# Gate rows sent singly at first, picked a layer earlier, and weights moved later

## The edit

Three things change. The first pair of sent rows (experts 10 and 11) is sent as two transfers of one row, with a semaphore of its own for the first; the later pairs stay as they were. ROWS_AHEAD is 5 instead of 4: TensorE's first picked row follows the hidden layer of expert 9 instead of that of expert 10, and five picked rows instead of four precede the loop of outputs; VectorE does five of the stored multiplies ahead of its loop. The transfers of the second part of the rotation weights are issued after tick 5 of the first block, instead of at step 6 of the stage before the blocks. The freed semaphore name `gateT_hi` is replaced by a wait within VectorE's own chain.

```diff
-ROWS_AHEAD = 4
+ROWS_AHEAD = 5
...
             at = n % len(sent_room)
+            if e == STORED:
+                return sent_room[at][:, 0, :], (s["first_sent"], 16)
             return sent_room[at][:, (e - STORED) % SENT, :], (s_sent[at], 16 * (n // len(sent_room) + 1))
...
             for m in front_steps:
                 moves(m - LEAD)
-                if m == 6:
-                    own_weights(1)
                 if m == 10:
                     quad_rows(1)
...
                     moves(TICKS * q + n)
+                    if q == 0 and n == 5:
+                        own_weights(1)
...
+                if n == 0:
+                    eng.dma_start(sent_room[0][:, 0, :], spill_gate[e, :].partition_broadcast(P)).then_inc(s["first_sent"], 16)
+                    eng.dma_start(sent_room[0][:, 1, :], spill_gate[e + 1, :].partition_broadcast(P)).then_inc(s_sent[0], 16)
+                    continue
                 eng.dma_start(sent_room[at], spill_gate[e:e + SENT, :].partition_broadcast(P)).then_inc(s_sent[at], 16)
...
                 hidden(k)
-                if k == STORED:
+                row = k + ROWS_AHEAD - STORED - 4
+                if row == 0:
                     wait("pick_done", 1)
                     wait("gateT_done", 1)
-                if k >= STORED:
-                    gate_row(k - STORED)
+                if row >= 0:
+                    gate_row(row)
...
-            eng.tensor_copy(gateT[0:E], gate_rows).then_inc(s["gateT_hi"], 1)
-            wait("gateT_hi", 1)
+            chain(eng.tensor_copy(gateT[0:E], gate_rows))
```

More of the change, by code:

```diff
@@ L268, in build @@
                  "attnT_ps attnT_ready wo_ps src2_done bvar brstd z2_ready z2T_ps x2T_ready x2_hi_done "
-                 "x2_lo_done logit_ps esel_done dve_chain gate_ready gateT_ps gateT_hi gateT_done hid_ps "
+                 "x2_lo_done logit_ps esel_done dve_chain gate_ready gateT_ps first_sent gateT_done hid_ps "
                  "relu_done gsel_ps stored_gated fused_gated hid_hi_done hid_lo_done held_hi_done held_lo_done "
```

## The computation

```python
s = complex_attention(xn)            # one head of 128 complex channels
src = xn + rel_attention(ln1(xn))    # 16 heads of 8, relative positions
x2 = ln2(src)
sel = sigmoid(x2 @ sel_w)            # 32 experts
scores, idx = top_k(sel, 4)
gate = (one_hot(idx, 32) * scores[..., None]).sum(-2)
h = relu(einsum('bsd,edh->bseh', x2, keys))
moe = einsum('bseh,ehd,bse->bsd', h, values, gate)
out = x + s * silu(src + moe)
```

## Baseline

| | |
|---|---|
| time, median of 3 runs | 165.34 us (165.16 to 166.27) |
| profiled execution, its own time | 165.42 us |
| span of its slowest core | 163.6 us (162.0 to 163.6 over the cores) |
| PE busy | 155.6 us (95%) |
| DVE busy | 119.3 us (73%) |
| ACT busy | 102.8 us (63%) |
| POOL busy | 101.3 us (62%) |
| chain that ended last | PE 68%, DMA 14%, issue 8%, POOL 3%, DVE 3% |

### One profiled run, no edit

One profiled execution on the slowest core, in us unless ns is written; L12 is line 12 of the kernel. 1 busy time (PEld: TensorE's weight loads), 2 busy tenths in 40 slices (PEclk: granted clock), 3 DMA queues, 4 the chain that ended last, 5 costly groups with the idle time before them and its releaser, 6 DMA issues.

```text
span 163.6 us, 2451 instructions; the slowest of 8 cores (162.0 to 163.6 us)
## 1 busy us (share of the span) xinstructions
PE 155.6 (95%) x775; PEld 107.1 (65%) x775; DVE 119.3 (73%) x239; ACT 102.8 (63%) x197; POOL 101.3 (62%) x90
## 2 busy tenths in 40 slices
PE   5998999999999999999999999999998999999980
PEld 2356775775564747477455636987875888888970
DVE  3638999999596979789673872568587875699154
ACT  3076989989468776778585955617764491486021
POOL 5694778499679684799830330260069999997021
PEclk9999999999999999999999999999999999999997
DMA  4993451333130301213120234000047998000001
GB/s 126 244 276 131 129 156 35 85 128 95 63 120 20 98 0 33 87 30 104 53 92 1 83 115 129 2 0 2 20 115 264 298 400 318 14 4 0 0 0 66
DMA packets 7765, 16.10 MB, mean 98 GB/s; under 512 B 1156, under 2 KB 2632, under 8 KB 7752
## 3 DMA queue, kind: packets, MB, share of 16 engines
q1 hardware_dynamic: 7176, 14.76, 28.1%
q10 hardware_dynamic: 576, 1.18, 2.6%
HBM read 13.58 MB, written 0.85 MB: 88 GB/s over the span
## 4 chain that ended last, share of the span: by engine, by line
PE 68%; DMA 14%; issue 8%; POOL 3%; DVE 3%; ACT 2%; ACTq 1%; POOLq 0%; DVEq 0%; SPq 0%
PE ps_score L749 8%; PE ps_acc L763 7%; PE ps_score L750 7%; DMA tables_pack<-in_tables 7%; PE ps_guard L705 6%; PE ps_turn L705 4%; DMA k_b<-spill_gate 4%; PE ps_acc L970 3%; PE ps_acc L967 3%; PE ps_acc L968 3%; PE ps_guard L690 2%; PE ps_turn L690 2%; PE ps_turn L944 2%; PE ps_score L944 2%; PE ps_score L950 2%
## 5 line engine op out<-in xcount | busy, mean ns | idle before, releaser
L1089 DVE TENSOR_REDUCE rowmax<-ps_guard 128x1 f32<-128x512 f32 x34 | 22.7, 682 | 8.1 <-PE ps_guard L705 7.9
L1528 POOL TENSOR_TENSOR u_b<-rot_a,u_a 78x512 fp32r<-78x512 f32 x16 | 20.8, 1301 | 10.6 <-ACT u_a L1341 10.5
L1516 POOL TENSOR_TENSOR rot_a<-rot_a,rot_b 128x512 f32<-128x512 f32 x16 | 20.5, 1282 | 5.0 <-DVE rot_b L1085 4.8
L749 PE MATMUL ps_score<-u_a,k_a 128*128 128x512 f32 x56 | 23.0, 412 | 0.1
L750 PE MATMUL ps_score<-u_b,k_b 107*128 107x512 f32 x56 | 22.2, 396 | 0.0
L1582 POOL TENSOR_TENSOR u_b<-prob,u_a 128x512 fp32r<-128x512 f32 x12 | 15.2, 1296 | 10.0 <-ACT u_a L1467 9.8
L1089 DVE TENSOR_REDUCE rowmax<-ps_turn 128x1 f32<-128x512 f32 x30 | 19.9, 682 | 0.1
L1412 ACT ACTIVATE prob<-ps_score 128x512 f32<-128x512 f32 x28 | 16.5, 596 | 4.5 <-PE ps_score L750 4.0
L1412 ACT ACTIVATE over_vals<-ps_score 128x512 f32<-128x512 f32 x24 | 14.1, 594 | 7.2 <-PE ps_score L750 7.2
L763 PE MATMUL ps_acc<-prob,vhead 128*32 128x512 f32 x64 | 16.5, 604 | 0.0
L749 PEld LDWEIGHTS ps_score<-u_a,k_a 128*128 128x128 f32 x56 | 10.5, 188 | 6.6 <-issue 2.3
(11 more groups left out here) (270 smaller groups left out, 403.1 us busy)
## 6 DMA issues: line engine op xcount, KB each, us to landing
k_b<-spill_gate SPq DMA_DIRECT2D x6, 512.0 KB, 7.1
k_a<-spill_gate SPq DMA_DIRECT2D x5, 512.0 KB, 10.7
stage<-in_keys SPq DMA_DIRECT2D x8, 256.0 KB, 3.0
stage<-in_values SPq DMA_DIRECT2D x8, 256.0 KB, 3.1
u_b<-u_a SPq DMA_DIRECT2D x8, 112.0 KB
prob<-in_main SPq DMA_DIRECT2D x1, 643.0 KB, 11.0
tables_pack<-in_tables ACTq DMA_DIRECT2D x1, 512.0 KB, 10.7
spill_k<-u_b SPq DMA_DIRECT2D x2, 256.0 KB, 2.2
```

What stands on the lines that cost most here:

```text
L749: mm(o, k_a[:, slot(h), keys_at], u_a[:, slot(h), :], start=True, stop=False)
L1089: eng.tensor_reduce(rowmax[:, n // TICKS, n % TICKS:n % TICKS + 1], work["guard", n][0], X, ALU.max)\
L1516: eng.tensor_tensor(rot_a[:, h % 2, :], rot_a[:, h % 2, :], rot_b[:, h % 2, :], ALU.add)\
L1528: eng.tensor_tensor(u_b[0:D, slot(h), :], rot_a[0:D, h % 2, :], u_a[0:D, slot(h), :].bitcast(F32), ALU.subtract).then_inc(s["u_lo_done"], 1)
```

## On the chip

The edit hardly moved the run time (-0.38%).

Over 20 runs the changed kernel took 164.95 us in the median, the kernel before 165.55 us over 20 runs beside it; the ratio is 0.9962 with a 95% interval of 0.9950 to 0.9973. The gain is about 0.6 us. The prediction was 164.6 us after 165.34, a ratio of 0.9955.

A forecast was written before the change was run, and what follows sets the result against it. TensorE was taken to set the pace, with one hole from waiting for the first sent pair; 0.7 us of waiting plus 0.2 of moved row, less about 0.2, gave 164.6 us after 165.34, range 163.9 to 165.5.

The forecast's parts named there:

- the sum of 0.9 us: Whole change: 0.7 us of waiting plus 0.2 of moved row, 0.9 us at most, about 0.2 taken off for a late row.
- the 0.7 put down to waiting: Wait before expert 14's hidden layer: eviction near 123.6 instead of 124.38, hidden layer near 124.4 instead of 125.12, saving 0.7 us.
- the earlier picked row: TensorE's first picked row goes out about 117.35 instead of 118.03, after its gate table at 116.56; moved row counted as 0.2 us.
- The wait that bounds the stage: TensorE's one hole, 117.40 to 125.10 us: hidden layer waited 0.79 us for VectorE's eviction, which waited for the first sent pair.
- The wait of 1.04 us: Eleventh layer's eviction on VectorE waited 1.04 us for the first pair of sent gate rows, issued at 117.40, in place near 124.3.
- the first row comes alone, half the bytes, so I expect it near 123: First sent pair split: its first row was to land near 123 us, where the pair was in place near 124.3.
- the strongest way to slower: Extra transfer shares DMA engines: first row no earlier, second about 1 us later, layers wait, near 166.3 us; no separate chance given.
- one more picked row, 0.23 us: On TensorE, one more picked row was to fit ahead of the waiting hidden layer, 0.23 us.
- VectorE as the next limit: One more multiply of about 0.7 us precedes the eviction: eviction near 123.6 us, hidden layer near 124.4.
- The weights: Later rotation weight transfers should bring nothing: TensorE was busy 4.00 of 4.00 us from 22 to 26, where they were issued.

## Review

### Why the prediction was right in time and wrong in one part

**The outcome and its cause.** Forecast: 0.4% faster. Measured: ratio 0.9962 (0.9950 to 0.9973) in the first 20 runs, 0.9985 (0.9969 to 1.0001) in 12 later runs. The main cause is the picked gate row sent one hidden layer earlier. With this part alone the kernel took 164.78 us beside 165.18 before (ratio 0.9979, 0.9964 to 0.9993); with the first pair's split into two transfers alone it didn't get faster (1.0019, 0.9997 to 1.0041), nor with the weights moved alone (1.0000, 0.9988 to 1.0012); and the change without the split measured the same as the whole beside it (0.9986 and 0.9985, both intervals reaching 1). That the time came out so near the forecast is in part luck: of the sum of 0.9 us, the 0.7 put down to waiting, which the row sent singly was to save, didn't come from it, and the earlier picked row, put at 0.2, brought about 0.35.

**The wait that bounds the stage: right in place, too large in size.** The prediction read from the slowest core that the hidden layer of expert 14 waits for the eviction of expert 10, and that for the first sent pair. That held: with this pair no longer waited for in the kernel before, every core took 16.4 to 16.5 us from the start of expert 9's hidden layer to that of expert 20, where four had taken 16.6 to 17.5, and the time fell to 164.81 us (ratio 0.9980, 0.9967 to 0.9993). But taking the whole wait away is worth 0.33 us, not the 0.7 that the sum had for a part of it. The wait of 1.04 us was that of one core in one execution: its pair landed 7.61 us after expert 9's hidden layer began, later than on any other core of the three traces with the old order and the pair sent whole: of the kernel before, with the weights moved alone, and with the pair not waited for (24 cores, the next at 7.26). Where the trace of before showed no wait, on cores 0, 3, 5 and 7, there was none to gain.

**The step that failed: "the first row comes alone, half the bytes, so I expect it near 123", and the wait that this was to save.** In the changed kernel the first row did land at 122.9 to 123.6 us on the four cores where it took longest. But the split isn't what saved the wait: with the change less its split the whole pair landed at 122.3 to 123.4 us on four such cores, and with the split alone the time didn't fall. There, on the cores where it took longest, the first row came sooner than the pair of before, but only by 0.4 us (6.14 instead of 6.58 us after issue), and the second row came 0.9 us later than the pair had. The eviction of expert 11 wants it 1.2 us after that of expert 10, and waited 0.93 us for it on one core. What the first row gave, the second took. This is in part what the prediction named as the strongest way to slower ("the second about 1 us later"); as a rival for the whole change it didn't win, because the earlier picked row's gain stayed.

**The earlier picked row: right, and undersized in its role.** The prediction had it going out at 117.35 with nothing new waiting; it went out at 117.33 and waited for nothing. It also had one more picked row, 0.23 us, fit into the wait. That is seen on two cores on which the pair landed equally late, one with the earlier picked row alone and one with the weights moved alone: expert 14 started at the same time (7.82 and 7.84 us after expert 9), expert 20 after 16.64 instead of 16.87. On cores without a wait the gain is 0.08 us (16.33 instead of 16.41). The term named as the smaller, 0.2 of 0.9, was the one that the runs confirm; that its run gained 0.35 us lies within the interval (0.1 to 0.6).

**VectorE as the next limit: right.** The eviction was forecast near 123.6 and the hidden layer near 124.4; they started at 123.49 and 124.22 on the slowest core. In the new order the eviction of expert 10 started no earlier than 6.83 us after expert 9 on any core of four traces (6.58 in the four with the old), as one more multiply stands ahead of it; so a row that lands a quarter of a microsecond later still isn't waited for.

**The weights: right.** Their later transfers were expected to bring nothing, and the kernel with these alone had a ratio of 1.0000.

**What stays open.** The first 20 runs show a gain of 0.63 us, 12 later runs about 0.25. The changed kernel took 165.0 and 164.9 us in the mean, the kernel before 165.6 and 165.1: it is the kernel before that differs. A longer wait for the pair in the first set would do that, as in its trace, where on four cores the gate table's store landed some 0.3 us later than elsewhere; but the trace is one execution, and this wasn't tried. The start of the kernel, which varies by some 0.9 us from core to core ahead of the first score tile, could do it too. Open is also how much of the earlier picked row's 0.35 us is the order itself (at most 0.23 us on two cores at equal landing), and whether the pair lands sooner with it: on the later core of each two neighbours 6.55 instead of 6.92 us after expert 9, in two traces against three.

### What to carry to other kernels

Work moved from behind a wait to before it is won even when the transfer lands no sooner: here one matmul of 0.23 us, at equal landing. Splitting a transfer helps its first consumer only if the second can bear what it loses; look at when each half is wanted. And before a wait on the slowest core is priced, look at the same wait on the other cores and in another trace: 1.04 us on one core was worth 0.33 us of the kernel's time (0.1 to 0.55).

### What the runs showed of the hardware

Sent rows land early on one core and late on its neighbour. In the trace of the kernel before, the pair took 4.0 to 5.2 us from issue on cores 0, 3, 5 and 7 and 6.3 to 6.9 on cores 1, 2, 4 and 6: one of each couple (0 and 1, 2 and 3, 4 and 5, 6 and 7), always the core that had issued later, counted from each core's own start. In all eight traces the first transfer took longer on the later core in 30 of 32 couples; in the other two it took the same within 0.13 us. Core 7 from 115 to 126 us, all DMA:

```profile
DMA packets 710, 2.52 MB, mean 229 GB/s; under 512 B 81, under 2 KB 81, under 8 KB 709
```

Core 6 in the same stretch:

```profile
DMA packets 431, 1.52 MB, mean 138 GB/s; under 512 B 48, under 2 KB 48, under 8 KB 430
```

Core 6 issued its pair 0.9 us after core 7 (117.40 and 116.51 us). Counted from 117.40 us, when both had issued, it still got 42% fewer bytes up to 126 us, 1.43 against 2.46 MB (167 and 286 GB/s), and so it is the late core that also waits. The Trainium skill's page "HBM Reference", under "Specifications (TRN2)", says that the two cores of an HBM domain share its bandwidth, each getting about 358 GB/s when both stream. Both cores stayed below that, at 167 and 286 GB/s, so the trace shows an uneven split between neighbours, but none of a bandwidth that, by this figure, is used up. That the memory is where they meet is argued from the pairing, not shown.

Also unexpected: halving a transfer's bytes (256 instead of 512 KB) took only 0.3 us off 6.29 on such cores, in the mean of all eight traces (0.4 off 6.58 between the split alone and the kernel before). And the second issue in this row of transfers held SyncE for 1.3 to 2.1 us on 12 of 64 cores, with the split and without, where 0.4 is usual.
